# Constant products on TensorE at three places of the first chunk

### What is the reference?

```python
e = jnp.stack([tbl_0[ids[:, 0]], ..., tbl_31[ids[:, 31]]], axis=1)     # 512 x 32 x 16
x0 = xk = e
for W in (W0, W1, W2):                                                 # 64 outputs each
    xk = relu(einsum('bmd,bhd,mhk->bkd', x0, xk, W))
    outs.append(sum(xk, axis=2))
h = concatenate([concatenate(outs, axis=1).reshape(512, -1), dense_ctx], axis=1)
h = maximum(h @ W_top1 + b_top1, 0)
h = maximum(h @ W_top2 + b_top2, 0)
y = h @ W_top3
```

### What does the change do?

At tile 0 of phase (2,0), tile 3 of (1,1) and tile 0 of (2,1) of the first chunk, TensorE multiplies a constant 128x128 matrix by 512 constant columns (bf16) 10, 8 and 10 times into the bank of `acc` that nothing is held in at the time. Nobody reads the products. The hook is appended to the list ahead of those of the next chunk's pair 0 (`layer0_steps(c + 1, 0)`).

```diff
+FILL = [(((2, 0), 0), 1, 10), (((1, 1), 3), 0, 8), (((2, 1), 0), 0, 10)]
...
+            def keep_warm(bank, n):
+
+                if bank == 0:
+                    pe.wait_ge(acts_out[0], 3)
+                else:
+                    pe.wait_ge(x0_copied, 2)
+                for _ in range(n):
+                    pe.matmul(acc[:, bank, :], ident, spread_sb[:, 0:GRP // P, :].rearrange("p t k -> p (t k)"),
+                              start=True, stop=True)
+
...
                 if c == 0:
                     hooks += [(at, lambda i=i: spread_first(i, True)) for i, at in SPREAD_LATER]
+                    hooks += [(at, lambda bank=bank, n=n: keep_warm(bank, n)) for at, bank, n in FILL]
                     hooks += [(PAIR1_X0, lambda: turn_x0_first(1)), (PAIR1_TURN, lambda: turn_first_pair(1))]
```

### What did one profiled run look like?

The page is one execution under the profiler, slowest core; times in us unless marked ns, Lnnn a source line. Parts: engine busy times, 40 slices in busy tenths (PEclk is TensorE's granted clock), DMA queues, the critical chain, the costliest instruction groups (busy, mean ns, idle before and its releaser), DMA issues.

```text
span 400.3 us, 4249 instructions
## 1 busy us (share of the span) xinstructions
PE 336.9 (84%) x1476; PEld 103.9 (26%) x1476; DVE 315.7 (79%) x285; ACT 157.3 (39%) x236; POOL 249.9 (62%) x184
## 2 busy tenths in 40 slices
PE   0035978699769599999899989698999999899997
PEld 0031212122213133232232323232323232222242
DVE  3621697998585689989999779699997997999910
ACT  0125346524622626365434453463433628041022
POOL 3877777760258887876877788868740424857700
PEclk9999989979989699999999999899999999999999
DMA  9501004997079999970199999921999999202000
GB/s 167 75 6 20 7 9 121 286 269 197 0 228 288 247 273 260 255 183 29 76 284 278 275 253 262 237 67 35 276 254 262 258 269 269 62 0 80 0 0 0
DMA packets 23965, 64.24 MB, mean 160 GB/s; under 512 B 12644, under 2 KB 16488, under 8 KB 16712
## 3 DMA queue, kind: packets, MB, share of 16 engines
q1 hardware_dynamic: 11784, 59.63, 56.0%
q10 hardware_dynamic: 8064, 3.29, 4.2%
q0 software_dynamic: 4096, 1.06, 2.4%
HBM read 62.90 MB, written 1.05 MB: 160 GB/s over the span
## 4 chain that ended last, share of the span: by engine, by line
PE 57%; DVE 15%; POOL 11%; issue 9%; ACT 4%; DMA 1%; ACTq 1%; SPq 0%; DVEq 0%; POOLq 0%
PE acc L752 45%; DVE z_v L663 10%; POOL z_g L329 4%; POOL rows L305 4%; PE x_ps L718 3%; POOL z_g L322 2%; DVE features L600 2%; PE q_ps L861 2%; ACT x_pool L412 2%; PE q_ps L718 2%; PE q_ps L746 1%; DVE rows L580 1%; PE x_ps L848 1%; DMA z_g<-base_first 1%; PE q_ps L697 1%
## 5 line engine op out<-in xcount | busy, mean ns | idle before, releaser
L663 DVE TENSOR_TENSOR z_v<-x_ps,x0b 128x1024 f32<-128x1024 f32 x204 | 235.8, 1213 | 24.4 <-PE acc L752 16.3
L752 PE MATMUL acc<-z_v,w_sb 128*64 128x512 f32 x836 | 207.7, 614 | 17.1 <-DVE z_v L663 9.7
L322 POOL TENSOR_TENSOR z_g<-x_pool,x0b 128x1024 f32<-128x1024 f32 x52 | 125.9, 2434 | 86.6 <-PE acc L752 35.7
L305 POOL DMA_INDIRECT rows<-table,ids_all x96 | 91.1, 949 | 27.8 <-issue 26.4
L752 PEld LDWEIGHTS acc<-z_v,w_sb 128*64 128x64 f32 x836 | 56.6, 140 | 143.2 <-issue 89.0
L752 PE MATMUL acc<-z_g,w_sb 128*64 128x512 f32 x208 | 55.4, 615 | 5.5 <-POOL z_g L322 5.4
L412 ACT ACTIVATE x_ps<-acc 64x512 f32<-64x512 f32 x58 | 33.1, 570 | 58.5 <-PE acc L752 58.0
L329 POOL DMA_INDIRECT z_g<-table,ids_first x32 | 32.7, 1021 | 14.8 <-issue 9.4
L752 PE MATMUL acc<-z_a,w_sb 128*64 128x512 f32 x140 | 38.5, 634 | 0.0
L412 ACT ACTIVATE x_pool<-acc 64x512 f32<-64x512 f32 x60 | 35.5, 592 | 1.5 <-DVE x_ps L630 0.6
L408 ACT ACTIVATE z_a<-x_ps 128x1024 f32<-128x1024 f32 x21 | 21.5, 1026 | 36.0 <-PE acc L752 31.6
(11 more groups left out here) (67 smaller groups left out, 123.7 us busy)
## 6 DMA issues: line engine op xcount, KB each, us to landing
x0b<-x_dram SPq DMA_DIRECT2D x56, 512.0 KB, 15.5
x0b<-x_dram SPq DMA_DIRECT2D x112, 256.0 KB, 16.9
rows<-table,ids_all POOLq DMA_INDIRECT x96, 7.8
w_sb<-w ACTq DMA_DIRECT2D x8, 128.0 KB, 5.3
x_dram<-x_t ACTq DMA_DIRECT2D x6, 128.0 KB, 1.9
z_g<-table,ids_first POOLq DMA_INDIRECT x32, 2.3
x0b<-w_top SPq DMA_DIRECT2D x1, 512.0 KB, 3.8
x0b<-w ACTq DMA_DIRECT2D x1, 256.0 KB, 4.6
```

The lines of the kernel that those rows point to most:

```text
L305: pool.indirect_dma_start(rows[:, f, :], None, table, bass.IndirectOffsetOnAxis(ids_all[:, c, f:f + 1], 0)).then_inc(gathered, 16)
L322: pool.tensor_tensor(z_g[:, k % RING_G, :], x_pool[:, p, :], x0b[:, p, t, :], ALU.mult).then_inc(z_g_made, 1)
L663: dve.tensor_tensor(z_v[:, k % RING_V, :], x_ps[:, p, :], x0b[:, p, t, :], ALU.mult).then_inc(z_v_made, 1)
L752: last = pe.matmul(acc[grp * K:(grp + 1) * K, p, :], w, z[:, grp * GRP:(grp + 1) * GRP], start=start, stop=stop)
```

### How fast was the old version?

| | |
|---|---|
| median of three runs | 403.86 us |
| profiled execution: time, span | 402.12 us, 400.3 us |
| busy: TensorE, VectorE, GpSimd, ScalarE | 336.9, 315.7, 249.9, 157.3 us |
| chain that ended last, share of the span | TensorE 57%, VectorE 15%, GpSimd 11%, ScalarE 4% |
| mean granted TensorE clock | 0.97 of full speed |

### What was predicted before the run?

The prediction took TensorE, slowed by its clock, to set the pace behind three first-chunk pauses. Gains of 1.7, 1.5 and 2.6 us sum to 5.8 us, giving 398 us, with a range of 394 to 402.5.

### What happened to the run time?

The edit saved 0.92% of the run time.

| | before | after |
|---|---|---|
| median | 402.67 us (400.05 to 406.35, 20 runs) | 398.44 us (396.32 to 401.62, 20 runs) |
| profiled execution: time, span | 402.12, 400.3 us | 397.24, 395.3 us |
| TensorE instructions, busy | 1476, 336.9 us | 1504, 338.1 us |
| mean granted clock of the profiled execution | 0.97 | 0.987 |

The ratio is 0.9908, with an interval of 0.9884 to 0.9931: 3.7 us won, between 2.8 and 4.7; the medians themselves differ by 4.2. The forecast of 398 us held, though its sum of 5.8 us was larger than what came.

What follows compares the result with a forecast made beforehand.

Steps and rivals of the forecast that it cites:

- Main cause: First chunk, behind three TensorE pauses: constant products in the pauses keep the clock up and win back the slow stretches, 5.8 us.
- First and third term: Behind the pauses of 4.01 and 4.13 us: full clock instead of slow products wins 1.7 and 2.6 us.
- Third group hidden behind ScalarE: Ten products ahead of the spreads ScalarE squares: spreads done by about 133.1, while ScalarE is busy until 133.79.
- The strongest way to no gain: Filler fails to hold the clock, ten products take 4.3 us, spreads pass 133.79: about 1.2 us lost, 405 us.
- Second term: Behind the pause of 3.60 us: one tile at 1.08 instead of 1.83, an estimated as much for the next, 1.5 us.
- A pause of 2.27 us costs no clock: First chunk: four products take 1.08 us after this pause, so filled pauses leaving under 2 us idle should keep the clock.
- Most of it reaches the end: Later chunks run TensorE nearly without a pause, so most of the 5.8 us won in the first chunk should last.
- The sum: Gains expected behind the three filled pauses of the first chunk, 1.7, 1.5 and 2.6 us, together 5.8 us.

### Why was the prediction right, and where a step of it failed?

The forecast was 398 us (394 to 402.5), most likely within 2%; the kernel took 398.44 us instead of 402.67, a ratio of 0.9908 (0.9884 to 0.9931). The three groups fill three pauses of TensorE in the first chunk: the first of 4.01 us ahead of phase (2,0), the second of 3.60 us within (1,1), the third of 4.13 us at the start of (2,1). The forecast added up what each should win: 1.7, 1.5 and 2.6 us, 5.8 in all.

**Main cause, right.** The gain is TensorE's clock behind the first and the third pause. Before the change twelve products behind the first pause took 5.30 us, with it 3.40, and the stretch to the next phase fell from 26.92 to 25.02 us. A tile behind the third pause fell from 1.98 to 1.08 us and the stretch behind it from 8.28 to 5.66. The granted clock rose from 0.70 to 1.00 between 80 and 90 us and from 0.69 to 1.00 between 130 and 140. That the products' work did it, and not the waits or an accident of order, shows in the run with all 28 products cut to 32 columns: 401.64 us, ratio 0.9985, twelve products again at 5.20 us. The Trainium skill's page "TensorE: Matmul & The Clock Gate", section "What's actually happening", says that "the default state is throttled, and activity releases the throttle"; the traces agree (5.30 against 3.40 us).

**First and third term, right in size.** Forecast 1.7 and 2.6 us, measured 1.90 and 2.62. Of the first pause's 2.1 us the forecast had kept 1.7, as VectorE and ScalarE would soon set the pace; all of the 1.90 us between 5.30 and 3.40 came through. With the third group alone the stretch behind its pause was 5.66 us too, so that place doesn't need the others.

**Third group hidden behind ScalarE, right.** The group stands ahead of the spreads that ScalarE squares, which were to be done before ScalarE is free for them. The spreads behind the ten products were issued from 130.97 and ended at 131.99, ahead of ScalarE's first square at 132.79. The strongest way to no gain, products at half clock that push the spreads out, didn't come: ten took 2.33 us.

**Second term, the step that failed.** It was 1.5 us, on the ground that the eight products lie inside a pause and leave too little of it to cost the clock. With the first and third group alone, the stretch from the first tile of phase (1,1) to behind the third pause was 27.16 us, the 27.15 of before; with the second group it was 28.46, a loss of 1.31, and 27.37 in an execution in which the clock stayed up. Of the 1.31 us, 1.12 arise at the start of the phase (the pause of 2.27 us, below). From the tile behind the second pause to behind the third, TensorE took 18.47 us before (134.96 − 116.49), 18.66 with the change (133.96 − 115.30).

Two things ate the term. First, the eight products stood ahead of the multiplication that frees a GpSimd buffer, so a GpSimd multiplication started late and ran beside VectorE's second split of the next chunk's rows (it subtracts one part of them and keeps the rest as bf16): 2.28 and 2.30 us instead of 1.00, and at full clock TensorE then waited 1.42 us for VectorE. With the group one tile later the split took 1.00 and 0.98 us, and with that later group alone the stretch was 26.10 us, 1.05 less than before, nearly all of it behind the second pause (17.38 against 18.47). So 1.5 us was too much even so. The Trainium skill's page "SBUF — State Buffer", section "Who interferes with whom", says that a VectorE instruction with two SBUF inputs contends with a GpSimd instruction that reads SBUF, and that issue order decides which of the two blocks. The traces agree: the split reads `rows` and `parts`, GpSimd's multiplication `x_pool` and `x0b`, and the split that began at 115.17 ended at 117.45, 0.79 us after GpSimd, which had begun at 113.50; that GpSimd took longer there too, 3.16 us, isn't explained by it. The third chunk shows it without any constant product near: there the first split of such rows took 3.03 us before the change (3.17 and 2.63 in two other traces) where GpSimd's multiplication had begun 0.11 to 0.64 us ahead of it, and 1.03 to 1.06 us in the five traces where the split began first.

Second, the clock behind the second pause held in two of the four traces with the group there; in the other two, one of them the whole change, it fell.

**A pause of 2.27 us costs no clock: a step that failed in the profiled execution.** The prediction took this from one pause of the one trace before, TensorE's wait ahead of phase (1,1), and measured the filled pauses by it. With the change the same pause of 2.26 us had a tile of 1.97 us behind it and a slow transpose, and the tile behind the second pause then came 9.80 us into the phase instead of 8.68: 1.12 us lost. In the run without the second group it held (1.08 us). It is left open how often this happens. Filling that pause too removed the slow tile, but that kernel took 400.52 us, ratio 0.9941 (0.9905 to 0.9977): the split beside GpSimd kept its stretch at 27.37 us, and the clock fell behind the third pause in that execution. Whether the fourth group itself costs something, the one trace can't tell.

**Most of it reaches the end, right.** The lead was 3.62 us behind the third stretch (143.24 against 139.62), 3.67 in the third chunk (257.06 against 253.39) and 5.0 at the end. In the other six traces the lead at the end differed from that behind the first chunk's stretches by 0.2 to 1.4 us, either way.

**The sum, and luck.** 1.90 + 2.62 − 1.31 = 3.21 us in the two traces, within the measured 2.8 to 4.7, where 5.8 was forecast. That the median came within 0.5 us of the forecast is luck: the forecast took 5.8 us from 403.86, the median of three runs, and the median of 20 runs before the change is 402.67. The start was 1.2 us too high and the gain 1.6 to 2.1 us too large, and the two nearly cancel.

### What carries over to other kernels?

Products on constants in a pause of TensorE can buy back the slow stretch behind it; price that stretch from the rows, and count it only where TensorE sets the pace behind the pause. Put them behind every instruction of TensorE that frees a buffer or feeds another engine: 1.8 us of harmless work in an idle slot moved a GpSimd multiplication onto a VectorE instruction, and that ate this place's gain (27.37 us instead of 26.10 for the stretch, both at full clock). Whether a pause costs clock isn't to be read from one trace; look at several executions. And start a forecast from more than three runs when the gain is about 1%.

### What did the runs show of the hardware that wasn't expected?

Pauses of one length go either way. In the eight traces of this study the pause of 2.26 to 2.27 us ahead of phase (1,1), where it wasn't filled, had a tile at half clock behind it in 2 of 7, and the one of 3.11 to 3.14 us in the third chunk in 5 of 8; a pause of 3.15 us or more ahead of the places of the change, where it wasn't filled or only with products of 32 columns, had slow tiles behind it in all 11. With products of 512 columns in it, what was left of the first pause (1.74 us) kept full clock in 4 of 4, of the third (1.97 us) in 4 of 5, of the second (1.62 to 2.13 us) in 2 of 4. These are not independent: the two traces that lost the clock behind the second pause are the two that had lost it behind the 2.26 us ten us earlier. Why, no run shows. The Trainium skill's page "TensorE: Matmul & The Clock Gate", in the section named above, says that the number of slow matmuls at a kernel's start varies from run to run; here it varied too whether the clock fell in the middle of one (2 of 7 and 5 of 8).

Which of two neighbours pays depends on which begins first, be it by little. In the third chunk a GpSimd multiplication and VectorE's first split begin at nearly the same time in all eight traces. In five the split began first, by 0.01 to 0.30 us, and took 1.03 to 1.06 us, and the multiplication 2.97 to 3.28; in three GpSimd began first, by 0.11 to 0.64 us, and took 2.36 to 2.37, and the split 2.63 to 3.17. Beside the second split in the first chunk it isn't as clean: GpSimd began 1.67 us ahead there in the trace of the change, and 1.34 with the fourth group, and yet took 3.16 and 2.83 us. Why is open; the profile's spans on GpSimd are rough.
